# A decoder layer's first stage: depthwise taps moved from TensorE products to ScalarE and VectorE, and the first pair of batches sent ahead into the attention maxima

## What was changed

- The convolution's input (B and C, then x) is projected once, in three pairs of products; ScalarE takes the unshifted tap with the bias out of PSUM, and VectorE adds the three shifted taps with one scalar_tensor_tensor for each tap and half. x is then transposed back to token rows on TensorE. The shifted copies of the tokens and the scaled weights fall away; the tap coefficients are loaded as one column per channel.
- The step sizes dt are folded into the scan's input (dt_ident, made on GpSimd like diag); the decay matrix is then multiplied by B and C in two instructions instead of sixteen.
- The gate z is projected later, half by half, through one bank.
- The outputs of pairs 0 to 3 are multiplied and gated before those of 4 to 7. Pair 0 alone goes through its RMS norm, layer norm and queries before the maxima; pairs 1 to 7 do so between the maxima of batch 0, their sums on VectorE after unit 4, their normalisation on GpSimd, and their products on TensorE after the units in REST_UNITS = (11, 13, 15, 17, 18, 19).
- The cross-attention's output bias is spread over the rows once and added to x by GpSimd ahead of the loop, where before each pair had a product for it.
- The mask is loaded and looked at later; constants and tap coefficients are loaded ahead of the key weights and the context.

The core of the diff (add_mamba and stats_of do for a list of pairs what was done for all: the scaled addition to x_sb, and bn_stats with bn_aggr):

```diff
-            sp.dma_start(cst[:, :], cst_d).then_inc(ld_c, 16)
-            sp.dma_start(key_mask[:, :, :], mask_t).then_inc(ld_k, 16)
+            sp.dma_start(ident, cst_d[:, 0:128]).then_inc(ld_i, 16)
             sp.dma_start(mw[:, :], mw_d).then_inc(ld_m, 16)
+            sp.dma_start(small_sb[:, :, :], small.unsqueeze(0).broadcast_to([PT, 3, MH])).then_inc(ld_s, 16)
+            for i in range(3):
+                first = (DI, 0, 128)[i]
+                sp.dma_start(tap_w[:, i, :], conv_w[:, first:first + 128].rearrange("k p -> p k"),
+                             allow_slow_non_contiguous=True).then_inc(ld_s, 16)
+            sp.dma_start(tap_b[:, :], rows[0:1, 0:DI].rearrange("o (c p) -> p (o c)", p=128),
+                         allow_slow_non_contiguous=True).then_inc(ld_s, 16)
+            sp.dma_start(row_sb[:, :], rows).then_inc(ld_s, 16)
+            sp.dma_start(cst[:, 128:CST_N], cst_d[:, 128:CST_N]).then_inc(ld_c, 16)
+            sp.dma_start(xw[:, :], xw_d).then_inc(ld_w, 16)
...
-                    mm(o, ones[0:1, 0:PT], row_sb[:, DI:DI + D], stop=False)
                     for a in range(2):
                         last = mm(o, o_all[:, a, j * PT:(j + 1) * PT], wo_pairs[:, a, :],
-                                  start=False, stop=(a == 1))
+                                  start=(a == 0), stop=(a == 1))
...
+            def project(banks, first, done):
+
+                for h in range(2):
+                    last = mm(banks[:, h, 0:HALF], w_in[:, first:first + 128], u_t[:, halves[h]])
+                last.then_inc(done, 1)
+
...
+            def transpose_x(c):
+
+                pe.wait_ge(sig["conv"], 18)
+                pe.wait_ge(sig["decay"], NP * (c + 1))
+                for j in half_pairs[c]:
+                    for h in range(MH):
+                        at = (j % 2) * DI + h * HD
+                        last = pe.transpose(st[1 - c][0:PT, (j % HP) // 2, at:at + HD], conv[1 + h][:, j * PT:(j + 1) * PT],
+                                            ident)
+                last.then_inc(sig["xc_ps"], 1)
+
+            project(st[1], 2 * DI, sig["in_ps"])
+            project(st[0], DI, sig["in_ps"])
+            pe.wait_ge(sig["dt_in"], 1)
+            project(mx_t, DI + 128, sig["in_ps"])
...
-            pe.wait_ge(sig["w_conv"], 1)
-            pe.wait_ge(sig["bias"], 1)
-            pe.wait_ge(sig["tap"], TAPS - 1)
-            for h in (1, 0):
-                if h == 0:
-                    pe.wait_ge(sig["dt_in"], 1)
-                for k in range(TAPS):
-                    last = mm(mx[h][:, 0:HALF], w_conv[:, k, DI:CONV], flat_tap[k][:, halves[h]],
-                              start=(k == 0), stop=(k == TAPS - 1))
-                last.then_inc(sig["bc_ps"], 1)
...
-            pe.wait_ge(ld_s, 48)
-            for j in range(NP):
-                if j % 2 == 0:
-                    pe.wait_ge(sig["decay"], 4 * (j // 2 + 1))
-                o = st[j // 4][0:PT, (j // 2) % 2, (j % 2) * DI:(j % 2 + 1) * DI]
-                mm(o, ones[0:1, 0:PT], row_sb[:, 0:DI], stop=False)
-                for k in range(TAPS):
-                    last = mm(o, flat_tap[k][:, j * PT:(j + 1) * PT], w_conv[:, k, 0:DI],
-                              start=False, stop=(k == TAPS - 1))
-                if j % 4 == 3:
-                    last.then_inc(sig["xc_ps"], 1)
-                if j in (1, 3, 5):
-                    value_product(b0, j // 2)
...
+            for c in range(2):
+                pe.wait_ge((sig["m_first"], sig["m_second"])[c], 1)
+                if c == 0:
+                    pe.wait_ge(sig["x_done"], 2)
+                for h in range(MH):
+                    for j in half_pairs[c]:
+                        last = mm(st[h][:, c, (j % HP) * PT:(j % HP + 1) * PT], x_s[:, j, h * HD:(h + 1) * HD],
+                                  m_t[:, j, h, :])
+                    last.then_inc(sig["y_ps"], 1)
+                if c == 0:
+                    key_product(b1, 2)
...
+            def mamba_output(j, o, ss):
+
+                for h in range(MH):
+                    last = mm(o, yg[:, h, j * PT:(j + 1) * PT], w_outn[:, h, :], start=(h == 0), stop=(h == 1))
+                last.then_inc(sig["o_ps"], 1)
+                for h in range(MH):
+                    last = mm(ss, sq[:, h, j * PT:(j + 1) * PT], ones[:, 0:1], start=(h == 0), stop=(h == 1))
+                last.then_inc(sig["ss_ps"], 1)
 
             pe.wait_ge(sig["yg"], 2)
+            pe.wait_ge(sig["sq"], 1)
+            pe.wait_ge(sig["z_done"], 4)
             pe.wait_ge(sig["w_outn"], 2)
-            for j in range(NP):
-                for h in range(MH):
-                    last = mm(mx[j // 4][0:PT, (j % 4) * D:(j % 4 + 1) * D], yg[:, h, j * PT:(j + 1) * PT],
-                              w_outn[:, h, :], start=(h == 0), stop=(h == 1))
-            last.then_inc(sig["o_ps"], 1)
-            pe.wait_ge(sig["sq"], 1)
-            for j in range(NP):
-                for h in range(MH):
-                    last = mm(pv[0:PT, j:j + 1], sq[:, h, j * PT:(j + 1) * PT], ones[:, 0:1],
-                              start=(h == 0), stop=(h == 1))
-            last.then_inc(sig["ss_ps"], 1)
-
-
-            key_product(b1, 0)
-            key_product(b1, 1)
-            for c in range(2):
-                pe.wait_ge(sig["xn"], NP + HP * (c + 1))
-                for j in half_pairs[c]:
-                    last = pe.transpose(st[0][:, c, (j % HP) * PT:(j % HP + 1) * PT], xn2[:, j, :],
-                                        ident[0:PT, 0:PT])
-                last.then_inc(sig["u2_ps"], 1)
-                if c == 1:
-                    key_product(b1, 2)
-                pe.wait_ge(sig["u2"], c + 1)
-                mm(mx[c][:, 0:HALF], wq_t, u2[:, halves[c]]).then_inc(sig["qa_ps"], 1)
+            mamba_output(0, pv[0:PT, 0:D], pv[0:PT, 256:257])
+
+            pe.wait_ge(any_done, 1)
+            mm(mx[0][0:1, 0:1], any_masked[:, :], ones[0:CK, 0:1]).then_inc(flag_ps, 1)
+            for a in range(2):
+                last = mm(mx[1][0:1, 0:D], col(bv_rows, a), wo_rows[:, a * D:(a + 1) * D], start=(a == 0), stop=(a == 1))
+            last.then_inc(sig["bias_ps"], 1)
+
+            pe.wait_ge(sig["yg"], 4)
+            pe.wait_ge(sig["sq"], 2)
+            pe.wait_ge(k_f_done, 2 * NKB)
+            for j in range(1, NP):
+                o = st[0][0:PT, 1, (j - 1) * D:j * D] if j < HP else st[1][0:PT, 1, (j - HP) * D:(j - HP + 1) * D]
+                mamba_output(j, o, ms[0:PT, j:j + 1])
+
+            pe.wait_ge(sig["xn"], NP + 1)
+            pe.transpose(st[0][:, 0, 0:PT], xn2[:, 0, :], ident[0:PT, 0:PT]).then_inc(sig["u2_ps"], 1)
+            pe.wait_ge(sig["u2"], 1)
+            mm(st[0][:, 0, 128:128 + PT], wq_t, u2[:, 0:PT]).then_inc(sig["qa_ps"], 1)
             for q in range(NG):
-                if q == 2:
-                    pe.wait_ge(sig["qa"], 2)
-                    for u in range(3):
-                        max_product(b0, u)
-                wait(pe, sig["q_hi"], q - 1)
-                for h in range(2):
-                    last = mm(st[(q + 1) % 2][0:3 * GR, h, 0:HALF], wq3[:, q * 3 * GR:(q + 1) * 3 * GR],
-                              u2[:, halves[h]])
-                last.then_inc(sig["q_ps"], 1)
-            for u in range(3, NU):
+                last = mm(st[1][0:3 * GR, 0, q * PT:(q + 1) * PT], wq3[:, q * 3 * GR:(q + 1) * 3 * GR], u2[:, 0:PT])
+            last.then_inc(sig["q_ps"], 1)
+            pe.wait_ge(sig["bias"], 1)
+            pe.wait_ge(flag_done, 1)
+            mm(mx[0][0:PT, 0:D], ones[0:1, 0:PT], row_sb[:, DI:DI + D]).then_inc(sig["bias_row"], 1)
+            pe.wait_ge(sig["bias_all"], 1)
+            pe.wait_ge(sig["x1"], 1)
+            pe.wait_ge(sig["ln_done"], 2)
+
+            def rest_inputs():
+
+                pe.wait_ge(sig["q_f"], NG)
+                pe.wait_ge(sig["qa"], 1)
+                for i, piece in enumerate(pieces):
+                    pe.wait_ge(sig["xn"], NP + piece.stop)
+                    for j in piece:
+                        last = pe.transpose(st[i][:, 0, (j - piece.start) * PT:(j - piece.start + 1) * PT], xn2[:, j, :],
+                                            ident[0:PT, 0:PT])
+                    last.then_inc(sig["u2_ps"], 1)
...
+            def rest_queries():
+
+                for i, t in enumerate(piece_tokens):
+                    pe.wait_ge(sig["u2"], i + 2)
+                    mm(st[i][:, 1, 0:t.stop - t.start], wq_t, u2[:, t]).then_inc(sig["qa_ps"], 1)
+
+            def rest_parts(q):
+
+                for i, t in enumerate(piece_tokens):
+                    if q >= 2:
+                        pe.wait_ge(sig["q_f"], NG + 2 * (q - 2) + i + 1)
+                    elif q == 1:
+                        pe.wait_ge(sig["qa"], i + 2)
+                    mm(st[i][0:3 * GR, q % 2, 0:t.stop - t.start], wq3[:, q * 3 * GR:(q + 1) * 3 * GR], u2[:, t]) \
+                        .then_inc(sig["q_ps"], 1)
...
```

(197 more changed lines are left out.)

288 lines of the change are left out of this document (139 added, 149 removed).

## What the kernel has to compute

```python
# 1. Mamba-2 block on u = layernorm(x)
zxbcdt = einsum('bld,ed->ble', u, in_proj_w)          # z 256, xBC 384, dt 2
dt = softplus(dt_part + dt_bias)
xBC = silu(depthwise_causal_conv(xBC, conv_w, 4 taps) + conv_b)   # x 256, B 64, C 64
for t in tokens:                                       # 2 heads of 128
    state = state * exp(dt * -exp(A_log)) + dt * x_t * B_t
    y_t = state @ C_t + D * x_t
yg = y * silu(z)
x = x + (yg * rsqrt(mean(yg * yg) + eps) * norm_w) @ out_proj_w.T
# 2. cross-attention of layernorm(x) on the context: 16 heads of 8, with biases
x = x + softmax(where(mask == 0, -1e-9, Q @ K.T / sqrt(8))) @ V @ wo.T + bo
# 3. on layernorm(x): RMS norm, self-attention with 16 heads, then RMS norm and
#    a mixture of 8 experts of width 256, the two largest logits of each token used
x = x + ffn(layernorm(x))
```

## Where the time went without the edit

| | before |
|---|---|
| time, median of 3 runs | 616.16 us (615.74 to 620.0) |
| profiled execution, own time | 622.82 us |
| span of its trace | 620.9 us |
| PE busy | 572.2 us (92%) |
| DVE busy | 377.7 us (61%) |
| ACT busy | 332.3 us (54%) |
| POOL busy | 227.3 us (37%) |
| chain that ended last, by engine | PE 84%, DVE 7%, ACT 4%, DMA 2%, issue 2% |

### Profiler output for the unedited kernel

The page is one execution under the profiler, slowest core; times in us unless marked ns, Lnnn a source line. Parts: engine busy times, 40 slices in busy tenths (PEclk is TensorE's granted clock), DMA queues, the critical chain, the costliest instruction groups (busy, mean ns, idle before and its releaser), DMA issues.

```text
span 620.9 us, 15971 instructions
## 1 busy us (share of the span) xinstructions
PE 572.2 (92%) x6090; PEld 442.3 (71%) x6090; DVE 377.7 (61%) x769; ACT 332.3 (54%) x459; POOL 227.3 (37%) x189
## 2 busy tenths in 40 slices
PE   1999768899999999999999999999998898699996
PEld 1557723687777787787787787787786574589996
DVE  4651257557666667667667667667745467666664
ACT  1321334476666676676676666666655255536321
POOL 2550059536336336336336336336122105500000
PEclk9999958799999999999999999999998758989999
DMA  8234107026736736736636736735700030000001
GB/s 277 96 75 87 50 2 149 4 85 134 170 98 133 163 91 142 165 90 141 162 95 139 168 92 136 168 95 119 150 2 2 14 124 2 1 1 2 1 0 31
DMA packets 19933, 56.69 MB, mean 91 GB/s; under 512 B 4534, under 2 KB 12855, under 8 KB 19636
## 3 DMA queue, kind: packets, MB, share of 16 engines
q1 hardware_dynamic: 19892, 56.15, 38.3%
HBM read 18.81 MB, written 0.46 MB: 31 GB/s over the span
## 4 chain that ended last, share of the span: by engine, by line
PE 84%; DVE 7%; ACT 4%; DMA 2%; issue 2%; SPq 1%; DVEq 0%; ACTq 0%
PE st L451 27%; PE mx L451 19%; PE ms L451 18%; PE pv L451 18%; DVE part_max L1009 3%; DMA ctx<-in_ctx_t 2%; PE mx L769 1%; ACT q_stack L1306 1%; DVE xn L898 1%; DVE s_max L1095 1%; DVE ffn L1144 0%; DVE x_sb L992 0%; ACT w_hi L1471 0%; PE st L735 0%; DVE s_rel L1101 0%
## 5 line engine op out<-in xcount | busy, mean ns | idle before, releaser
L1009 DVE TENSOR_REDUCE part_max<-mx 128x1 f32<-128x500 f32 x329 | 219.8, 677 | 124.7 <-PE mx L451 124.7
L1311 ACT ACTIVATE p<-st 125x896 f32<-125x896 f32 x192 | 176.0, 917 | 93.2 <-PE st L451 87.6
L451 PE MATMUL mx<-k_hi,q_blk 128*128 128x500 f32 x329 | 158.8, 492 | 3.0 <-DVE part_max L1009 0.7
L451 PEld LDWEIGHTS st<-q_stack,k_stack 97*125 97x125 f32 x768 | 112.4, 191 | 19.1 <-issue 12.1
L451 PE MATMUL st<-q_stack,k_stack 97*125 97x224 f32 x768 | 119.5, 278 | 0.6 <-ACT q_stack L1306 0.6
L451 PE MATMUL pv<-p,v 125*32 125x112 f32 x3072 | 94.7, 263 | 1.4 <-ACT p L1311 1.4
L1562 POOL TENSOR_TENSOR k_hi<-k_f,ones 128x500 fp32r<-128x500 f32 x48 | 49.0, 1020 | 102.8 <-ACT k_f L1295 63.0
L451 PEld LDWEIGHTS mx<-k_hi,q_blk 128*128 128x128 f32 x329 | 62.4, 193 | 33.8 <-DVE part_max L1009 28.7
L451 PEld LDWEIGHTS pv<-p,v 125*32 125x32 f32 x3072 | 70.9, 110 | 20.5 <-issue 14.4
L1565 POOL TENSOR_TENSOR k_lo<-k_f,k_hi 128x500 fp32r<-128x500 f32 x48 | 60.2, 1255 | 3.8
L1596 POOL TENSOR_TENSOR u_col<-u_mask 128x112 f32<-128x112 f32 x16 | 6.7, 419 | 137.5 <-DVE u_mask L1048 133.0
(11 more groups left out here) (210 smaller groups left out, 650.6 us busy)
## 6 DMA issues: line engine op xcount, KB each, us to landing
k_stack<-k_hi SPq DMA_DIRECT2D x128, 187.5 KB, 4.7
ctx<-in_ctx_t SPq DMA_DIRECT2D x48, 250.0 KB, 2.7
k_stack<-k_lo SPq DMA_DIRECT2D x64, 187.5 KB, 4.8
w<-in_w SPq DMA_DIRECT2D x1, 2048.0 KB, 7.9
fw<-in_fw SPq DMA_DIRECT2D x1, 1029.0 KB, 11.8
conv_sb<-in_conv_w SPq DMA_DIRECT2D x1, 768.0 KB
xw<-in_xw SPq DMA_DIRECT2D x1, 516.0 KB, 10.7
mw<-in_mw SPq DMA_DIRECT2D x1, 450.5 KB, 9.1
```

The source lines that it names most:

```text
L451: return pe.matmul(o, lhs, rhs, start=start, stop=stop, skip_group_check=True)
L1009: dv.tensor_reduce(part, scores, AX, ALU.max).then_inc(mx_read, 1)
L1311: ac.activation(split(p_sb[s % PB][:, :]), st[s % 2][0:CK, :, 0:HALF], ACT.Exp) \
```

## Expected

The start of the first score product was taken to bound the gain: 110.35 us before, near 89 after x_s near 41, 20 us to the first maximum and about 28 behind it. With 21 us gained, it predicted 595 us, 584 to 607.

## On the chip

New time over old: 0.9688, so faster.

| | before | after |
|---|---|---|
| time, median | 617.56 us (615.74 to 620.0, 4 runs) | 599.21 us (595.23 to 600.02, 4 runs) |
| ratio to before | | 0.9688, 95% interval 0.9629 to 0.9746 |
| profiled execution, own time | 622.82 us | 599.32 us |
| span of its trace | 620.9 us | 597.5 us |
| first score product can start | 110.35 us | 97.23 us |

The kernel is 18.4 us faster by the medians. The profiled execution of before lay 5 us above its median, so the two spans (23.4 us apart) overstate the gain.

The account below looks back on a forecast made before the run.

Parts of the forecast that it names:

- the convolution's products leave TensorE's chain: First stage up to x_s: tap products fall away on TensorE, x_s ready near 41 us instead of 63.7, about 22 saved.
- the stage then becomes VectorE's: First stage: eighteen VectorE taps at 0.55 to 0.6 us, 10.5 us in all, in series with the scans, set the pace.
- 41 us was forecast for x_s: End of the first stage: x_s ready near 41 us instead of 63.7.
- only pair 0 then has to pass: From x_s to the first maximum: 20 us instead of 30.4, so the first maximum starts near 61 us, 33 early.
- the output and square products of the seven other pairs: On TensorE ahead of pair 0's queries: 7/8 of 3.75 and 3.06 us, or 6.0 us.
- the stretch from the first maximum to the first score grows: Maxima 14.1 us, seven pairs' sums and statistics 4.6, remaining queries about 8 more: from 16.2 to about 28 us.
- the first score at 89 us: Start of the cross-attention's first score product: near 89 us, 21 us gained.
- the sum had put at nothing: From the first score on: the loop over sixteen batches is untouched and moves as a block; no tail gain was named.
- The way to a slower kernel, late tap weights: Tap weights land some 30 us late, holding time-step chain and taps: near 625 us; slower by over 1%: chance 0.03.

## Looking back

### Why the prediction was right, and where its terms were off

The main cause of the gain is the new first stage. Put alone into the kernel before, with the old order behind it and the output bias still as products, it took 594.60 us against 618.58 before (ratio 0.9621, 95% interval 0.9571 to 0.9671), by the medians more than the whole change with 599.21 us (0.9688, 0.9629 to 0.9746; the two intervals overlap). In that trace the gated output comes at 46.90 us instead of 68.77. What fell away there is TensorE's: the eighty tap and bias instructions for x, in four groups of about 5.04 us each, 20 us of the chain. The folded step sizes, the later gate and the earlier keys of the second batch came in the same run and were not taken apart. The new order of the pairs costs time, and the early output bias gives some of it back.

The prediction of 595 us (584 to 607) held: 599.21 us is 4.2 us above its middle. Its steps, one by one:

- That the convolution's products leave TensorE's chain, about 22 us saved by x_s: right. x_s was ready at 42.20 us instead of 63.70 (21.5 us). With the early start alone in the kernel before (the projections no longer behind the products that wait for the key weights and the context), x_s came only 2.5 us earlier and the time fell 3.2 us, so most of this is not the early start.
- That the stage then becomes VectorE's, with taps and scans in series: wrong, though the sizes held. The eighteen taps took 10.5 us, 0.58 us each, where 0.55 to 0.6 was estimated from a pass of twice the columns, and the scans ended at 33.91 us. TensorE came to the transposes of x only at 36.59 and 40.26 us, behind key and value products of the first two batches, shows no wait for VectorE between 10 and 42 us, and still set the pace, with short waits for GpSimd and ScalarE (1.55, 0.73 and 0.77 us). That 41 us was forecast for x_s and 42.20 measured is in this part luck.
- That only pair 0 then has to pass, 20 us from x_s to the first maximum: the mechanism was as described, the size was off. It took 24.8 us to the first maximum's product (67.00), by which the prediction counted, and 25.6 us to VectorE's reading of it. The mis-sized term is the output and square products of the seven other pairs, taken as 6.0 us from rows of the kernel before, which ran at granted clock 1.00. In the changed kernel TensorE first waits 2.46 us for the second half's squares, behind pair 0's norms on ScalarE; the granted clock falls to 0.50, and these products take 11.4 us. With dense products added in that wait, whose results nobody reads, the clock stayed at 1.00, the same products took 5.7 us, x_s to the first maximum's product took 18.3 us, and the kernel took 594.93 us (0.9606, 0.9536 to 0.9676; this interval overlaps the changed kernel's). The Trainium skill's page "TensorE: Matmul & The Clock Gate" (Part 1: The HAM clock gate) says that the engine's clock drops to 1.2 GHz after it has idled and returns to 2.4 GHz when it is kept busy. The trace agrees on the two levels (0.50 and 1.00) and on the fall, but not on the return if busy is what the profile counts: from 52 to 60 us TensorE was busy 4.00 of each 4.00 us, at 0.50.
- That the stretch from the first maximum to the first score grows from 16.2 to about 28 us: nearly right, 30.2 by the same count (29.4 from VectorE's reading of it). VectorE's sums and statistics of seven pairs took 4 us (70.84 to 74.76), GpSimd's normalisation 6.2 us (75.44 to 81.59), during which TensorE, in its own order, stopped before unit 12, and the queries came after.
- Together these steps put the first score at 89 us; it came at 97.23, so 13.1 us were gained there and not 21. The time still came within 4.2 us of the forecast, because the tail gained something that the sum had put at nothing; that the two errors partly cancel is luck. What the tail gained is the early output bias: putting the bias back as products cost 3.6 us by the medians (602.82 against 599.21, intervals overlapping), and in the traces the stretch of output products ahead of the self-attention went from 2.0 to 6.25 us, part of it by a fall of the clock within it. From the fourteenth batch's u_col to the end, the three traces with the early bias take 169.3 to 170.4 us and the four with the bias as products 173.3 to 178.9; how much of that spread is the bias itself isn't told apart from the scatter of single runs.
- The sum had the new order nearly neutral (10 us gained up to the first maximum, 12 given back behind it). It is a loss. Behind the same first stage, the old order reads its first maximum at 71.40 us and the new one at 67.82, 3.6 us earlier; but from there to the first score the old order takes 16.1 us and the new one 29.4. With the bias as products in both, the old order took 594.60 us and the new one 602.82, with intervals that don't touch, and in the traces it was 10.4 us ahead at the fourteenth batch. The old order with the early bias was not run. Keeping pair 0 alone but running the others ahead of the maxima was worse still (605.83 us): the new order pays for splitting the pairs, and running them between the maxima saves only part of that.
- The way to a slower kernel, late tap weights, didn't come about: VectorE added the bias to the step sizes, which waits for the last of these loads, at 14.56 us, right behind the products it reads. The delay of some 30 us that the prediction gave it was worked out from no row, and no run shows it.

How much of the order's loss is the lower clock and how much is the longer chain of small steps was not separated: filling TensorE's idle time gave back 4.3 us by the medians, with overlapping intervals, where the two orders are 8.2 us apart, and that kernel still had 0.50 in places (about 61.4 to 71.6 us among them). In its trace the first score came 4.9 us earlier than in the changed kernel, but TensorE then waited for a load of context (to 122.49 us), and at the fourteenth batch it was 2.4 us ahead.

### What to carry to other kernels

Before a stage is split so that one piece can go ahead, add up what the rest then costs as a chain of its own: here the first maximum came 3.6 us earlier and the first score 9.7 us later. A product's time from the old trace holds only if the engine arrives there in the same state; look for a new wait in front of it and at the granted clock of the rows it was taken from. Which engine sets the pace of a changed stage is read from who waits for whom, and not from the work that was added to it: VectorE took over 10.5 us of taps here and still ended ahead of TensorE. When several things are changed together, undo each one and also put the strongest one in alone: the undone parts (6.6 us for the order between the maxima, 3.6 us for the bias) had suggested that each of them helps, and only the run of the first stage alone showed that the order as a whole does not.

### What the runs showed of the hardware beyond that

- Behind a wait of 2.46 us the short products of seven pairs ran all their 11.4 us at the lower clock, although the profile counts TensorE busy throughout; the traces with the bias put back and with the other pairs ahead of the maxima show the same wait and the same fall. In the kernel before and in the one with the first stage alone, the same kind of short products, behind waits of 1.18 and 0.1 us, ran at 1.00 to their end, and the clock fell at about 76.6 and 55.0 us, some 1 us after the last of them (75.62 and 53.76 us). Dense products put into the 2.46 us kept the clock at 1.00, and by the medians the added work made the kernel faster (594.93 us against 599.21, intervals overlapping).
- With TensorE's work filled, VectorE became the one that was late: after its q_blk it stood idle 5.58 us until 65.71 us, with nothing shown that it waits for, at the place where it reads the mask's flag and enters the branch with the maxima. In the changed kernel the same gap was 2.66 us and ended with TensorE's product. Loads of context moved 198 GB/s from 60 to 64 us in the first case, and next to nothing (4 GB/s) moved from 64 to 68 us in the second. The Trainium skill's page "Runtime: NRT & Kernel Launch" (Instruction fetch mechanics) says that a taken branch to code that is not yet fetched waits for a transfer; the traces show packets of an instruction queue in both stretches, which fits, but no run here isolates it.
